# A multi-stage transformer kernel on one core: when the first attention's query weights are loaded, and where its value-bias constant is computed

## The diff under test

The large tile `big` is allocated outside the first attention. The first layer norm issues the loads of Wq and of the query bias into it, after its own loads. TensorE no longer waits for `set_up` before the queries; VectorE works out the small weights after its first tile of queries and ScalarE waits for them only where it stores the first turned queries. The constant of the value bias is computed by TensorE after the scores of slot 0, and VectorE copies it after the subtraction of slot 0.

```diff
 def layer_norm(..., ahead=None):
                 for i, src in enumerate(g_src):
                     sync.dma_start(g[:, i:i + 1], src.to_broadcast([P, 1])).then_inc(g_in, 16)
+            if ahead is not None:
+                ahead(sync)
...
 def attention0(...):
-        big = sp.sb("big", [P, 12288])
...
         def _(sync):
-            sync.dma_start(wq, Wq.rearrange("(c p) n -> p c n", p=P)).then_inc(wq_in, 16)
-            sync.dma_start(bq_all, bq.to_broadcast([P, NH * HD])).then_inc(bias_in, 16)
             sync.dma_start(qkn[:, 0:1], qn_w).then_inc(bias_in, 16)
...
             pe.wait_ge(wq_in, 16)
-            pe.wait_ge(set_up, 2)
             for n in range(NT + 2):
...
             square_sums(0)
-            pe.wait_ge(wo_in, 16)
-            for h in range(NH):
-                mm = pe.matmul(OB[0:S, 0:D], bvw[:, h // G, :], wo[:, h, :], start=(h == 0), stop=(h == NH - 1))
-            mm.then_inc(cst_ready, 1)
+            def constant():
+                pe.wait_ge(wo_in, 16)
+                pe.wait_ge(set_up, 2)
+                for h in range(NH):
+                    mm = pe.matmul(OB[0:S, 0:D], bvw[:, h // G, :], wo[:, h, :], start=(h == 0), stop=(h == NH - 1))
+                mm.then_inc(cst_ready, 1)
+
             for s in range(NSLOT):
                 scores(s)
+                if s == 0:
+                    constant()
...
-            dve.wait_ge(bias_in, 16 * 5)
-            own(dve.tensor_scalar(qkn[:, 2:3], qkn[:, 0:1], qkn[:, 1:2], SOFT, ALU.mult, ALU.mult))
-            dve.tensor_copy(bvw[:, :, :], bv[:, :].unsqueeze(2).to_broadcast([P, NKV, S])).then_inc(set_up, 1)
+
+            def weights_ready():
+                dve.wait_ge(bias_in, 16 * 4)
+                own(dve.tensor_scalar(qkn[:, 2:3], qkn[:, 0:1], qkn[:, 1:2], SOFT, ALU.mult, ALU.mult))
+                dve.tensor_copy(bvw[:, :, :], bv[:, :].unsqueeze(2).to_broadcast([P, NKV, S])).then_inc(set_up, 1)
...
+            dve.wait_ge(bq_in, 16)
             for n in range(NT + 1):
                 if n < NT:
                     shift_queries(n)
+                if n == 0:
+                    weights_ready()
...
             def result(b):
                 dve.wait_ge(wo_ready, b + 1)
-                if b:
+                if b == 0:
+                    dve.wait_ge(cst_done, 1)
+                else:
                     dve.wait_ge(stored, 16 * b)
...
-            dve.wait_ge(cst_ready, 1)
-            dve.tensor_copy(cst[:, :], OB[0:S, 0:D]).then_inc(cst_done, 1)
-            dve.wait_ge(cst_done, 1)
             invert_keys(0)
             for s in range(NSLOT):
                 evacuate(s)
                 maximum(s)
                 subtract(s)
-                if s:
+                if s == 0:
+                    dve.wait_ge(cst_ready, 1)
+                    dve.tensor_copy(cst[:, :], OB[0:S, 0:D]).then_inc(cst_done, 1)
+                else:
                     outputs(s - 1)
...
         def _(act):
-            act.wait_ge(set_up, 2)
             def store_queries(n):
                 r = rows_in(n)
+                if n == 0:
+                    act.wait_ge(set_up, 2)
...
 def build_program(...):
+        wq_in, bq_in = sp.sem("wq_in"), sp.sem("bq_in")
+        with nc.sbuf_tensor("all_big", [P, 12288], F32) as big:
+            def queries_ahead(sync):
+                sync.dma_start(big[:, 0:4096].rearrange("p (c n) -> p c n", c=DC),
+                               a["Wq0"].rearrange("(c p) n -> p c n", p=P)).then_inc(wq_in, 16)
+                sync.dma_start(big[:, 4096:6144], a["bq0"].to_broadcast([P, NH * HD])).then_inc(bq_in, 16)
+
+            layer_norm(nc, "ln0", ident, xres, xnT, x_src=a["x"], g_src=g_src, gates=gates, ahead=queries_ahead)
+            attention0(nc, ident, ones, xnT, big, wq_in, bq_in, a["ctxT"], ...)
```

More of the change, by code:

```diff
@@ L105, in _, with layer_norm @@
             pool.memset(ones[:, :], 1.0).then_inc(made, 1)
-def layer_norm(nc, stage, ident, xres, xnT, xrow=None, x_src=None, g_src=None, gates=None, add_src=None, gate=None):
+def layer_norm(nc, stage, ident, xres, xnT, xrow=None, x_src=None, g_src=None, gates=None, add_src=None, gate=None,
+               ahead=None):
     HALVES = ((0, 4), (4, NT))
@@ L206, with attention0 @@
 SOFT = float(HD) ** -0.5
-def attention0(nc, ident, ones, xnT, ctxT, maskT, Wq, bq, Wk, bkT, Wv, bvT, Wo, qn_w, kn_w, out):
+def attention0(nc, ident, ones, xnT, big, wq_in, bq_in, ctxT, maskT, Wk, bkT, Wv, bvT, Wo, qn_w, kn_w, out):
     G = NH // NKV
@@ L260, in attention0 @@
         OB, MB = bank[6], bank[7]
-        names = ("wq_in", "w_in", "wo_in", "bias_in", "mask_in", "stored", "set_up", "own",
+        names = ("w_in", "wo_in", "bias_in", "mask_in", "stored", "set_up", "own",
                  "q_ready", "q_evac", "q_squared", "q_var", "q_sd", "q_rs", "q_norm", "q_turned", "q_done", "cst_ready", "cst_done",
@@ L265, in attention0 @@
                  "sum_own", "sum_done", "tree_own", "sum_spread", "sum_copied", "inverted", "pv_done", "o_evac", "wo_ready", "wo_evac")
-        (wq_in, w_in, wo_in, bias_in, mask_in, stored, set_up, own_,
+        (w_in, wo_in, bias_in, mask_in, stored, set_up, own_,
          q_ready, q_evac, q_squared, q_var, q_sd, q_rs, q_norm, q_turned, q_done, cst_ready, cst_done,
@@ L1867, in build_program @@
         g_src = [a[n][0:1, i:i + 1] for i in range(2) for n in ("g_xattn", "g_ffn")]
-        layer_norm(nc, "ln0", ident, xres, xnT, x_src=a["x"], g_src=g_src, gates=gates)
-        attention0(nc, ident, ones, xnT, a["ctxT"], a["maskT"], a["Wq0"], a["bq0"], a["Wk0"], a["bk0T"], a["Wv0"],
-                   a["bv0T"], a["Wo0"], a["qn_w"], a["kn_w"], add0.rearrange("(b s) d -> b s d", b=B))
+        wq_in, bq_in = sp.sem("wq_in"), sp.sem("bq_in")
[5 more added lines that the diff above has]
+            layer_norm(nc, "ln0", ident, xres, xnT, x_src=a["x"], g_src=g_src, gates=gates, ahead=queries_ahead)
+            attention0(nc, ident, ones, xnT, big, wq_in, bq_in, a["ctxT"], a["maskT"], a["Wk0"], a["bk0T"], a["Wv0"],
+                       a["bv0T"], a["Wo0"], a["qn_w"], a["kn_w"], add0.rearrange("(b s) d -> b s d", b=B))
         with nc.sbuf_tensor("all_xrow", [P, NT, D], F32) as xrow:
```

## What the kernel has to compute

```python
# x: 8 x 100 x 256, ctx: 8 x 1444 x 256, 16 query heads, 4 key/value heads, head size 128
h = _layernorm(x)
q = (h @ Wq + bq).reshape(b, s, NH, HD).transpose(0, 2, 1, 3)
k = (ctx @ Wk + bk).reshape(b, se, NKV, HD).transpose(0, 2, 1, 3)
v = (ctx @ Wv + bv).reshape(b, se, NKV, HD).transpose(0, 2, 1, 3)
k = jnp.repeat(k, GROUPS, axis=1)
v = jnp.repeat(v, GROUPS, axis=1)
q = _rmsnorm(q, qn_w)
k = _rmsnorm(k, kn_w)
probs = jax.nn.softmax(jnp.einsum('bhsd,bhed->bhse', q, k) * scale + attention_mask[:, None, :, :], axis=-1)
out = jnp.einsum('bhse,bhed->bhsd', probs, v).transpose(0, 2, 1, 3).reshape(b, s, NH * HD) @ Wo
x = x + jnp.tanh(g_xattn[0]) * out
```

## Where the time went without the edit

| what | us or share |
|---|---|
| median of 3 runs | 3297.55 |
| the profiled execution, its own time | 3290.12 |
| span of the profile | 3288.4 |
| TensorE busy | 2645.9 (80%) |
| VectorE busy | 2445.4 (74%) |
| ScalarE busy | 1720.7 (52%) |
| GpSimd busy | 1612.6 (49%) |
| mean granted TensorE clock, share of full | 0.928 |

### Its profile

One profiled execution on the slowest core, in us unless ns is written; L12 is line 12 of the kernel. 1 busy time (PEld: TensorE's weight loads), 2 busy tenths in 40 slices (PEclk: granted clock), 3 DMA queues, 4 the chain that ended last, 5 costly groups with the idle time before them and its releaser, 6 DMA issues. The chain is left out here.

```text
span 3288.4 us, 50427 instructions
## 1 busy us (share of the span) xinstructions
PE 2645.9 (80%) x19857; PEld 1698.7 (52%) x19857; DVE 2445.4 (74%) x3300; ACT 1720.7 (52%) x1717; POOL 1612.6 (49%) x710
## 2 busy tenths in 40 slices
PE   6899999999999994879952767766766677667689
PEld 3566666656656663567741344444444444444356
DVE  5466666666575663229995999999999999999742
ACT  3333334333333431015541788888888888888720
POOL 0122322322232321006672788888888888888810
PEclk9899999999999996889975898999999999998889
DMA  3000000000000002223432788788778878887620
GB/s 130 1 19 2 19 2 19 20 2 19 2 18 2 1 2 75 91 97 94 116 83 77 142 161 159 147 155 165 141 149 153 165 139 151 155 161 139 119 68 11
DMA packets 714302, 276.97 MB, mean 84 GB/s; under 512 B 655568, under 2 KB 695632, under 8 KB 713680
## 3 DMA queue, kind: packets, MB, share of 16 engines
q1 hardware_dynamic: 714064, 273.74, 39.8%
HBM read 95.75 MB, written 20.63 MB: 35 GB/s over the span
## 5 line engine op out<-in xcount | busy, mean ns | idle before, releaser
L1711 DVE CUSTOM_DVE_ANT_0 a_sc<-a_banks,a_sq 128x1536 f32<-128x1536 f32 (+1 forms) x800 | 1284.3, 1655 | 16.9 <-PE a_banks L1760 13.7
L1645 POOL TENSOR_SCALAR a_pt<-a_pp 128x3072 bf16<-128x3072 uint8 x400 | 1091.2, 2751 | 240.3 <-DMA a_pp<-a_pi 222.2
L1658 ACT ACTIVATE a_pi<-a_sc,a_nb 128x2888 uint8<-128x2888 f32 x400 | 1076.0, 2691 | 241.0 <-DVE a_nb L1679 235.6
L1760 PE MATMUL a_banks<-a_kb,a_qb 128*128 128x512 f16 (+1 forms) x2304 | 627.6, 383 | 367.3 <-DVE a_mx L1711 354.4
L311 POOL TENSOR_TENSOR a_big<-a_big 128x2400 f32<-128x2400 f32 x32 | 168.4, 5261 | 910.2 <-ACT a_big L671 910.2
L1797 PEld LDWEIGHTS a_banks<-a_vb,a_pt 128*128 128x128 bf16 (+1 forms) x9216 | 366.1, 97 | 215.6 <-POOL a_pt L1645 44.2
L1760 PEld LDWEIGHTS a_banks<-a_kb,a_qb 128*128 128x128 f16 x2304 | 166.0, 99 | 548.6 <-DVE a_mx L1711 429.9
L1797 PE MATMUL a_banks<-a_vb,a_pt 128*128 128x16 bf16 (+1 forms) x9216 | 381.1, 171 | 30.6 <-POOL a_pt L1645 30.4
L396 PE MATMUL a_banks<-a_QT,a_KT 128*128 128x400 f32 (+1 forms) x768 | 277.9, 514 | 0.9
L533 DVE SCALAR_TENSOR_TENSOR a_big<-a_banks,a_krs,a_mt 128x400 f32<-128x400 f32 (+1 forms) x384 | 241.3, 633 | 43.0 <-PE a_banks L396 31.5
L410 PE MATMUL a_banks<-a_big,a_V 128*128 128x400 f32 (+1 forms) x768 | 270.1, 504 | 0.0
(11 more groups left out here) (248 smaller groups left out, 3278.5 us busy)
## 6 DMA issues: line engine op xcount, KB each, us to landing
a_cx<-in_ctxT SPq DMA_DIRECT2D x8, 1444.0 KB, 5.9
a_kb<-k_split SPq DMA_DIRECT2D x16, 722.0 KB, 4.7
a_kl<-k_split SPq DMA_DIRECT2D x16, 722.0 KB, 6.9
kv_ctx<-in_ctxT SPq DMA_DIRECT2D x20, 512.0 KB, 4.5
k_split<-kv_kT SPq DMA_DIRECT2D x80, 128.0 KB, 2.4
m_wi<-in_wi SPq DMA_DIRECT2D x8, 1024.0 KB, 8.5
m_wo<-in_wo SPq DMA_DIRECT2D x8, 1024.0 KB, 10.9
a_pp<-a_pi SPq DMA_TRANSPOSE x400, 3.7
```

The costliest lines, as they stand in the source:

```text
L1645: pool.tensor_scalar(pt[:, g], pp[:, g].bitcast(U8).rearrange("p b (q s) -> p b s q", s=2), 1.0, 0.0, ALU.mult, ALU.add).then_inc(conv_don ...
L1658: act.activation(pi[:, g, 0:RK], sc[:, (NR * t + g) % NPAIR, :], ACT.Exp, bias=nb[:, t % 2:t % 2 + 1], scale=1.0, accum_out=sums[:, j % 3, ...
L1711: dve.tensor_tensor_reduce(sc[:, (NR * t + g) % NPAIR, UAT[s]:UAT[s] + w], flat[:, s * 3 * BANK:s * 3 * BANK + w], sq[:, column[t]:column[ ...
L1760: mm = pe.matmul(psum[:, b, 0:w], qb[:, par, g, qt * P:(qt + 1) * P], kb[:, par, at:at + w], start=True, stop=True)
```

## A guess before measuring

Serial stretches before the slots, then a nearly always busy TensorE, were taken to bound the kernel. Gains of 12.9 us (early loads) and 6.1 us (constant) sum to 19.0: 3297.55 - 19.0 = 3278.5 us, range 3271 to 3285.

## Timing with the edit

New time over old: 0.9918, so faster.

| | before | after |
|---|---|---|
| median, us | 3299.72 (6 runs, 3297.44 to 3305.54) | 3273.14 (6 runs, 3269.34 to 3277.31) |
| ratio, 95% interval | | 0.9918 (0.9905 to 0.9931) |
| span of the profile, us | 3288.4 | 3267.6 |
| mean granted clock | 0.928 | 0.929 |

The kernel is faster by 26.6 us by the medians; the interval of the ratio makes that 22.8 to 31.3 us. The two profiled executions lie 20.8 us apart. The busy time hardly moves, as on this page of the changed kernel: what is gone is waiting.

What follows compares the result with a forecast made beforehand.

Steps and rivals of the forecast that it cites:

- The start of the queries: Start of the first attention: with Wq and its bias loaded ahead, TensorE starts near 19.4 us, not 32.26; 12.9 us gained.
- the constant's move: Slot 0: 7.15 us plus 0.42 us copy leave the path; about 1.1 and up to 0.4 return; 6.1 us gained.
- VectorE's 0.6 us for the small weights: VectorE during the queries: working out the small weights, 0.6 us, falls into its wait for the squares.
- Up to 2 us more from a full clock at the start: Start of the queries: up to 2 us more if TensorE, idling less before, starts them at full clock.
- That a lead in slot 0 reaches the end of the attention whole: First attention's slots: bringing slot 1 forward brings the attention's end forward, and the stages' barriers pass it on.
- The reason given, TensorE busy for 79.46 of 80 us: Running slots: TensorE is busy 79.46 of 80 us, so an earlier slot 1 means an earlier end of the attention.
- The strongest way to the other side: Slots, some 1,100 us: granted clock 0.92 instead of 0.94 costs some 24 us, ending at 3303 us; chance of slower 0.02.

## Looking back

### Why the prediction was right

The forecast was 3278.5 us with a range of 3271 to 3285, a gain of 19.0 us. The measured 3273.14 us lies in the range; the gain was 26.6 us (22.8 to 31.3) at first and 21.7 us (14.5 to 25.1) when both kernels were timed again. The start of the queries came as forecast; the constant's move gave about 2 us more than its term, and a lead gained in slot 0 was not passed on whole. That the total still fell into the range owes something to luck, as single executions of one kernel scatter more widely than the range is.

**Main cause.** The engines no longer wait at the start of the first attention for loads. Before, Wq landed at 27.0 us and the last small weights, behind 3 MB of Wq and query bias, at 31.4 us, and TensorE started the queries at 32.26 us. Now the 3 MB are issued from 5.84 us on, while the layer norm runs, the small weights are off TensorE's path, and the queries start at 19.06 us. With this part alone the kernel gained 12.6 us (7.6 to 18.1). The second cause is the move of the value bias' constant behind the scores of slot 0: alone it gained 6.0 us (2.3 to 10.6).

**The start of the queries, forecast as 12.9 us gained at about 19.4 us.** Right: 13.2 us at 19.06; the two early loads, forecast to have landed by 18.1 us, had landed at 17.2. The 3 MB did not slow the layer norm's own load, whose first reduction even began 0.25 us earlier (6.56 against 6.81 us). The small weights mattered: with TensorE waiting for them again, but Wq loaded early, the queries started at 22.85 us, so 3.8 of the 13.2 us hang on that reordering once the load is early.

**VectorE's 0.6 us for the small weights, forecast as hidden.** Right: they run in the gap ahead of the squares' sum, and 0.17 us of that gap is left.

**Up to 2 us more from a full clock at the start.** It didn't come: VectorE still waited 3.87 us for the first bank of queries (22.93 - 19.06), as before (3.79 us), and the half-speed stretch was longer than before: the second bank was taken up at 25.70 us, 2.8 us after the first, where it had been 2.1 us. The forecast's reason, that TensorE idles less, did not carry: it had stood idle for 1.41 us and not 14.36, and yet its first products started 0.85 us apart, as before, and 0.43 us apart only later. That slow stretch lasted 6.0 us here and 3.4 to 6.0 us in four other traces with the early load, against 4.4 us in both traces of the kernel before.

**The constant, forecast as 6.1 us: the term that was mis-sized.** Its pieces were nearly right: the first scores gained 6.8 us on the work before them, 0.9 us of the constant's 7.15 stuck out of the gap (the maximum was ready at 119.87 us and turned at 120.78), where 1.1 was forecast, and the copy fits behind the subtraction, where up to 0.4 us had been allowed for it. What was missing is the clock. Before, TensorE stood idle for 6.07 us in that gap, the granted clock was 0.80 over that gap and 0.62 in the next stretch, and the first key projection of slot 1 took 5.03 us. With the constant filling the gap the clock stayed at 1.00 and the projection took 3.29 us, so from the turned to the spread maximum 3.56 us passed and not 5.75. That this is the filling and not the moment was tested in one trace: the changed kernel with one product of sixteen left in the constant, its first scores as slow, reached the turned maximum 0.7 us sooner, but had a clock of 0.64 and spread the maximum 1.3 us later. All four traces that leave the gap empty show it (4.85 to 5.03 us for the key projection), and all four that fill it do not (3.29 us). With the constant moved and the loads left alone, slot 0 gained 8.2 us instead of 6.1. In the changed kernel's first trace 1.5 us of that was hidden by first scores at partly half clock (9.85 us); in its second trace they took 8.45 us.

**The first output projection, not forecast.** It took 9.4 to 9.5 us in all four traces of kernels that leave TensorE idle in slot 0 (both of the kernel before, the one with only the loads moved, the one with the constant cut short), and 7.12 us in three of the four that fill the gap, 7.94 us in the fourth. It does not all count as gain: in two of these three the slot just ahead took 35.3 us and not 33.7, which leaves 0.9 us, in the fourth trace 0.6 us is left, and only the changed kernel's first trace gained 2.5 us. The pattern of the eight traces is not a test of the cause, and there was none.

**That a lead in slot 0 reaches the end of the attention whole.** This step failed in most traces. Against the same trace of the kernel before, the changed kernel's lead went from 19.6 us at slot 0's spread maximum to 22.1 at the next stage in one trace and from 20.8 to 16.6 in the other; with the loads alone moved it went from 11.0 to 1.5, with the constant alone from 8.5 to 4.3. The reason given, TensorE busy for 79.46 of 80 us, covers slots in which the clock had fallen a little: in the changed kernel's second trace three of the first four slots took 33.7 to 33.8 us, whether at a mean granted clock of 1.00, with TensorE busy for 32.3 us, or at 0.95, with it busy for 33.6 us, and the slot at 0.90 took 35.3 us. Small falls are taken up by idle time of TensorE, larger ones are not.

**What stays open.** 13 + 8.2 + 0.6 to 2.5 makes 22 to 24 us at the sixth slot, and the two medians are 26.6 and 21.7 us. All times taken together, 52 executions of the kernel before (median 3297.5 us) and 12 of the changed kernel (3275.6 us), lie 21.9 us apart; the six executions of the kernel before in the first comparison were high among its own, at 3299.72. That the sum comes near is not proof of it, as the later slots can give back several us. Single executions of the kernel before lie between 3289.8 and 3306.1 us, and two traces of the changed kernel, equal in instructions, differed by 5.5 us at the end of the first attention (22.1 and 16.6 us ahead of the same trace of before), by where the granted clock fell in the slots. That the 5 us between the medians are this scatter is the likeliest reading; it is not shown. The Trainium skill's page "TensorE: Matmul & The Clock Gate" (What's actually happening) says that the watch which gates the clock runs free and does not restart with the kernel, so that one kernel meets it in different phases. The two traces of the changed kernel agree with it; the two traces of the kernel before, whose slots repeat each other within 0.02 us, neither need it nor speak against it.

**The strongest way to the other side,** a lower clock in the slots costing 24 us, did not occur as an effect of the change, but the mechanism is real on a smaller scale: one trace of the kernel with only the loads moved lost 9.5 us of its 11 us lead in the slots. Over all the slots the mean granted clock was 0.95 before and 0.96 and 0.95 in the changed kernel's two traces.

### What to carry to other kernels

A stage's first loads can be issued in the stage before it, into memory that is free by then, and every wait that the small ones force should stand where their values are first used; each is worth reading as its own term (here 9.4 us for the early load and 3.8 us for the small weights). Work moved off the critical path into a long gap of TensorE can pay twice, since it also keeps the clock up for what follows (here 2.2 us on top of the 6 us it left). So where work on the path follows a gap of some 6 us, as here, its time in the trace holds a part at half speed, and filling the gap wins that part back. Where executions of one kernel scatter by 15 us, ten of them put a part worth 6 us only between 2.3 and 10.6 us. Leads read stage by stage near the edit then tell more than the span; far behind it a single trace misleads, as the 1.5 us of the kernel with only the loads moved, whose median gained 12.6 us.

### What the runs showed of the hardware

- In slot 0 an idle time of 6.07 us (three traces) or 5.47 us (one) of TensorE was followed each time by a granted clock of 0.62 to 0.64 over the next 5.6 to 5.8 us, and the key projection took 4.85 to 5.03 us. With the gap filled it took 3.29 us, at a granted clock of 1.00, in four traces out of four.
- The clock also fell with TensorE busy, in some executions only, in or shortly behind the 24 products of one column each that sum the keys' squares. In the changed kernel's first trace it was 1.00 up to 103 us, 0.73 over the next microsecond and 0.50 up to 106 us, inside and behind these products and with no idle time ahead, and the first scores took 9.85 us; in its second trace it stayed at 1.00 and they took 8.45 us. In five of the eight traces the work behind these products in slot 0 took 1.4 to 1.7 us longer than the same work in the others. Ahead of the slow first output projection the fall came in the same place, 1.3 us behind these products (1.00, then 0.54).
- With 3 MB issued ahead of them the loads of 512 bytes to 2 KB landed 9.2 to 9.7 us after their issue in three traces, without it after 1.7 to 2.0 us in five.
- The profile gives a granted clock of 1.00 for the first stretch of the queries in the changed kernel (19.2 to 28.2 us), though TensorE's first products started 0.85 us apart there and 0.43 us apart later. There the column does not show the half speed, and the distance of equal products does.
